# Four graph layers: POOL holds the second indirect DMA of a batch until the four of the batch ahead have landed

**Profiler page.** How to read it: one execution, slowest core, us unless ns; L and a number is a source line. 1 busy time by engine, 2 the same in 40 slices (tenths; PEclk the granted TensorE clock), 3 DMA queues, 4 the chain that set the end, 5 groups by cost and what they waited for, 6 DMA issues and landing times. The chain is left out here.

```text
span 7605.2 us, 89502 instructions
## 1 busy us (share of the span) xinstructions
PE 4139.3 (54%) x21338; PEld 3265.5 (43%) x21338; DVE 4005.8 (53%) x10248; ACT 1172.4 (15%) x2430; POOL 4927.0 (65%) x5229
## 2 busy tenths in 40 slices
PE   4233333257753666666388888844444435555557
PEld 4122222146642444455255555533333335555544
DVE  7555554589986545444755555541111125665555
ACT  2100000000003111111344444331111100000003
POOL 1677777334324777776577777737777777777751
PEclk7555555566556888887677777765555557778768
DMA  2466666423312555555122222313232323333340
GB/s 87 129 168 168 170 168 167 96 81 97 93 57 56 145 142 143 140 141 100 43 68 69 69 69 69 60 52 76 77 77 77 76 71 101 103 103 102 103 65 17
DMA packets 608363, 740.81 MB, mean 97 GB/s; under 512 B 124392, under 2 KB 435569, under 8 KB 607869
## 3 DMA queue, kind: packets, MB, share of 16 engines
q1 hardware_dynamic: 452094, 389.34, 19.3%
q0 software_dynamic: 155776, 345.75, 18.7%
HBM read 539.56 MB, written 198.34 MB: 97 GB/s over the span
## 5 line engine op out<-in xcount | busy, mean ns | idle before, releaser
L678 POOL DMA_INDIRECT e_ring<-table,gather_i x1760 | 1780.0, 1011 | 569.4 <-issue 534.7
L678 POOL DMA_INDIRECT at_ring<-keys_values,gather_i x880 | 929.0, 1056 | 328.8 <-issue 246.1
L1558 POOL DMA_INDIRECT rows_by_src<-rs_out,key x880 | 857.1, 974 | 325.6 <-issue 261.6
L678 POOL DMA_INDIRECT bw_ring_f<-table,gather_i x880 | 876.4, 996 | 274.2 <-issue 267.3
L777 PE MATMUL at_pq<-arena,at_hot_t 128*128 x2640 | 379.8, 293 | 881.8 <-DVE at_hot_t L788 881.6
L1533 PE MATMUL rs_ph<-nodes,rs_hot_t 128*128 x1760 | 451.2, 438 | 702.8 <-ACT rs_out L1545 650.8
L1249 PE MATMUL e_pa<-e_msg,e_hot 128*128 128x128 f32 x3520 | 634.4, 337 | 186.1 <-DVE e_msg L1293 178.4
L1533 PEld LDWEIGHTS rs_ph<-nodes,rs_hot_t 128*128 128x128 f32 x1760 | 388.5, 325 | 765.3 <-issue 765.2
L777 PEld LDWEIGHTS at_pq<-arena,at_hot_t 128*128 128x128 bf16 x2640 | 274.9, 104 | 986.9 <-issue 928.2
L1249 PEld LDWEIGHTS e_pa<-e_msg,e_hot 128*128 128x128 f32 x3520 | 562.2, 243 | 220.7 <-DVE e_msg L1293 212.0
L1522 DVE TENSOR_SCALAR rs_hot_t<-rs_rows,part 128x512 f32<-128x512 bf16 x220 | 116.7, 531 | 980.3 <-PE rs_ph L1533 963.9
(11 more groups left out here) (403 smaller groups left out, 8269.4 us busy)
## 6 DMA issues: line engine op xcount, KB each, us to landing
rows_by_src<-e_filler SPq DMA_DIRECT2D x220, 260.0 KB
bw_ring_r<-rows_by_src SPq DMA_DIRECT2D x220, 260.0 KB
edge_values<-at_ring SPq DMA_DIRECT2D x220, 256.0 KB, 3.1
as_ring<-edge_values SPq DMA_DIRECT2D x220, 256.0 KB, 2.6
at_rows<-local_rows SPq DMA_DIRECT2D x220, 128.0 KB, 4.3
e_rows<-local_rows SPq DMA_DIRECT2D x220, 128.0 KB
e_ring<-table,gather_i POOLq DMA_INDIRECT x1760
rs_rows<-local_rows SPq DMA_DIRECT2D x220, 128.0 KB, 3.3
```

What stands on the lines that cost most here:

```text
L678: pool.indirect_dma_start(ring[:, r, u, :], None, table, bass.IndirectOffsetOnAxis(index, 0)).then_inc(arrived[r], 16)
L1558: pool.indirect_dma_start(table, bass.IndirectOffsetOnAxis(place, 0), out[:, r, u, :], None, bounds_check=SLOTS - 1, oob_is_err=False).the ...
```

**Timings so far.**

- median of three executions: 7611.03 us
- the profiled execution, its own time / its span: 7606.92 us / 7605.2 us
- busy: POOL, PE, DVE, ACT: 4927.0, 4139.3, 4005.8, 1172.4 us
- POOL L678, scores (`at_ring`), 880 issues: 929.0 us busy, 328.8 us idle before them
- POOL L678, last sum (`bw_ring_f`), 880 issues: 876.4 us busy, 274.2 us idle before them
- DMA: hardware queue, software queue: 19.3% and 18.7% of 16 engines

**Computes.**

```python
def _L0_gnn_ref(...):            # attention, 8 heads
    ke = k[src] + e
    alpha = jnp.einsum('ehd,ehd->eh', q[dst], ke) / jnp.sqrt(d)
    ...
    agg = jax.ops.segment_sum(w[:, :, None] * (v[src] + e), dst, num_segments=n)
def _L1_gnn_ref(...):            # edge MLP
    h = jax.nn.relu(jnp.concatenate([x[src], x[dst], edge_attr], -1) @ W1.T + b1)
    agg = jax.ops.segment_sum(h @ W2.T + b2, dst, num_segments=x.shape[0])
def _L2_gnn_ref(...):            # filter
    W = ssp(edge_attr @ mlp_w0.T + mlp_b0) @ mlp_w2.T + mlp_b2
    agg = jax.ops.segment_sum(c[:, None] * (W * h1[src]), dst, num_segments=n)
def _L3_gnn_ref(...):            # means both ways, then a GRU cell
    a_in = _seg_mean(feat_in[src], dst, N)
    a_out = _seg_mean(feat_out[dst], src, N)
    h = _gru_cell(jnp.concatenate((a_in, a_out), axis=1), h, ...)
x = _layernorm(x + _L0_gnn_ref(...))   # and so on for the four layers
```

**Modification.** Before the second of the four indirect DMAs of a batch, POOL now waits until the semaphore of the batch ahead shows that all four of its transfers have landed. The first batch of a stage has no such wait. `gather_rows` serves four stages, the other place is the scatter. No instruction of work is added, moved or removed.

```diff
@@ gather_rows
         for u in range(U):
+            if u == 1 and k > 0:
+                pool.wait_ge(arrived[(k - 1) % R], 16 * U * ((k - 1) // R + 1))
             index = c.gather_i[:, k * U + u:k * U + u + 1]
             pool.indirect_dma_start(ring[:, r, u, :], None, table, bass.IndirectOffsetOnAxis(index, 0)).then_inc(arrived[r], 16)
@@ stage_rows_by_src
                 for u in range(U):
+                    if u == 1 and k > 0:
+                        pool.wait_ge(scattered[(k - 1) % R], 16 * U * ((k - 1) // R + 1))
                     place = c.key_i[:, k * U + u:k * U + u + 1]
                     pool.indirect_dma_start(table, bass.IndirectOffsetOnAxis(place, 0), out[:, r, u, :], None,
                                             bounds_check=SLOTS - 1, oob_is_err=False).then_inc(scattered[r], 16)
```

**Estimate beforehand.** POOL's chain of indirect-DMA issues was taken to set all five stages; an average delay of 0.58 us x 1,100 batches adds 640 us to 7,611 us, with nothing given back: 8,250 us predicted, 8 times in 10 between 7,940 and 8,560.

**Outcome.** The edit cost 11.6% of the run time.

The changed kernel takes 8489.06 us (8475.21 to 8495.68), the kernel before in the same sessions 7604.8 us (7598.09 to 7622.7). The ratio is 1.1157 with a 95% interval of 1.1144 to 1.1169: 884 us slower. The span of the profiled execution is 8510.6 us.

A forecast was written before the change was run, and what follows sets the result against it.

The forecast's parts named there:

- The direction: Whole kernel: the added wait makes it slower, chance 0.94; faster was given 0.02.
- lengthened one for one: All five stages: POOL sets the pace, so whatever holds it back lengthens the stage by as much; 1,100 batches.
- the landing comes 0.2 to 0.3 us after the present start, every time.: Second issue of each batch: the awaited landing comes 0.2 to 0.3 us after its present start, E + 1.55.
- 0.45 to 0.6 us a batch: Delay per batch if POOL still needs its 0.30 us gap after the landing, outside the scores and scatter.
- 0.6 to 0.85: Scores and scatter: estimated delay per batch in us, larger because they have more in flight.
- the forecast of 640 us: All five stages: average delay of 0.58 us x 1,100 batches, added on the path.
- its allowance for late landings: Upper end: if landings are late or waking POOL costs more than the gap, 0.85 us x 1,100 gives 8,550 us.
- They take nothing off POOL's chain.: PE, DVE and ACT already wait for POOL and take nothing off its chain, so nothing gives the time back.
- the gap of 0.30 us: Before POOL's held second issue: POOL still needs 0.30 us after the landing; if overlapped, only about 275 us is lost.
- The rival: Second issues: consumers' starts overstate the landing by 0.2 to 0.3 us, time stays 7,611 us; within 0.3% had chance 0.04.

**Why the time went up by 884 us, and where the prediction was off.**

**The main cause.** POOL issues every indirect DMA of the five stages, and its chain of issues sets their time. The change makes it wait, once in a batch, for the fourth transfer of the batch ahead, which had landed behind POOL's back until then. With E the end of that fourth issue, POOL used to start the second issue of the next batch at E + 1.55 us. The landings come at medians of E + 1.6 to E + 2.5, and POOL needs another 0.26 us to restart, 0.77 us in the scatter. The 1,095 waits cost 0.8 us a batch on the average (884 / 1,100). That it is the being held, and not the wait as such, is shown by the same waits put before the fourth issue, where POOL comes 2.5 us later: 7623.39 us against 7619.49, ratio 1.0008 (0.9996 to 1.0019). Only 30 of them held POOL there, for 47 us together.

**The direction, and the chain.** The prediction said that a stage is lengthened one for one by what holds POOL. This holds: over the five stages POOL's idle time before its issues grew by 993 us and its issues got 68 us shorter, and the stages took 924 us longer. With the wait in the scatter alone the kernel took 8028.71 us, 409 more than the kernel before, the scatter went to 1533 us, and the gather stages kept their times to within 3 us.

**The size: "the landing comes 0.2 to 0.3 us after the present start, every time."** This is the step that failed. It was read from two batches, one in the scores, where a consumer started at E + 1.84, and one in the first edge stage, where one started at E + 1.72. Both were of the early kind: the medians of these stages in the kernel before are E + 2.44 and E + 2.36 (batches 8 to 215). Over the whole first edge stage of the kernel before, the landing comes at E + 1.59 when the 128 KB load of the local rows is issued after E + 0.7, and at E + 2.9 to E + 3.0 when it is issued between E - 1.1 and E + 0.3. The prediction gave 0.45 to 0.6 us a batch to this stage and 0.6 to 0.85 to the scatter; they took 0.95 and 1.79. The second edge stage took 0.15, well under the 0.45 to 0.6 given. So the forecast of 640 us became 884, and 8,250 us became 8,489, inside the range of 7,940 to 8,560 and near its upper end. The range owed that to its allowance for late landings, whose cause it did not name, and in part to luck. Against the middle of the prediction's own figures the scatter took some 235 us more and the first edge stage some 95 more, and the second edge stage gave 80 back. (These figures average to 0.605 us and not to 0.58, which is 665 us and not 640.) The scores came out at 0.77 us, inside the 0.6 to 0.85 given, although the landing there was read too early, since their median landing moved from E + 2.44 to E + 2.02; why it moved was not tried.

**What makes the landings late.** In the scatter the landing was at a median of E + 1.43 before the change and is at E + 2.37 after it, so the wait is not only exposed to a latency, it makes that latency longer. The landing releases ACT, ACT releases PE, PE releases DVE's one-hot (the matrix by which PE picks rows), and the one-hot frees a buffer for the next row load. Once POOL waits for the landing too, all of this repeats with each batch, and the load falls 0.8 us before the end of the fourth issue nearly every time (189 of 208 batches). Holding that same load until a landing, about 2.2 us later against E, brought the landing to E + 1.32, the scatter from 1518.7 to 1293.5 us and the kernel to 8277.47 us. In the first edge stage leaving the row load out took the stage from 1342.6 to 1207.2 us; leaving out the four small loads of edge attributes instead gained nothing (1349.2 us), and neither did moving the 260 KB stores behind the stage (1345 us). So two row loads account for 225 + 135 = 360 of the 924 us, each measured by itself and not both together. What makes the landings of the scores and of the last sum late (E + 2.02 and E + 1.89 at the median) was not tried.

The Trainium skill, "DMA: Bandwidth & Descriptors", section "SWDGE vs HWDGE vs iDMA", says that queues fed by software and by hardware are served in turn within a DMA engine. The trace agrees as far as it goes: in the scatter, with the load in flight, the fourth transfer keeps the DMA engines busy by a share of 0.05 to 0.14 from E + 0.50 to E + 1.75, without it by 0.44 and 0.36 for half a microsecond. Why loads of one kind, 128 KB written from a few repeated rows, delay it and stores twice as large do not was not tried.

**"They take nothing off POOL's chain."** This missed too, the other way. The prediction took an issue for 0.94 to 0.97 us, but an issue takes longer beside some DVE instructions, and the pause changes which ones it meets. POOL's issues in the two edge stages took 1780.0 us before and 1686.5 after. In the second one the fourth issue of a batch took 1.31 us on the average before and 1.02 after. It used to overlap DVE's instruction on `e_soft` for 0.52 us, and after the change for 0.19 us (medians). This is why that stage paid only 33.5 us, though POOL's gap before the second issue grew from 0.30 to 0.72 us. In the scatter it went against the change: the fourth issue grew from 0.98 to 1.13 us on the average, some 35 us of that stage's 395, where DVE's one-hot used to start 0.44 us into the issue and now starts 0.18 us before it (medians). A long fourth issue of the second edge stage, beside `e_soft`, in the timeline of the kernel before:

```profile
4201.09 0.69 DVE L1299 SCALAR_TENSOR_TENSOR e_soft<-e_pos,e_tmp 128x512 f32<-128x512 f32 x1
4201.26 1.34 POOL L678 DMA_INDIRECT e_ring<-table,gather_i  x1 [0.30 <-issue]
...
4202.90 0.94 POOL L678 DMA_INDIRECT e_ring<-table,gather_i  x1 [0.30 <-issue]
```

The Trainium skill, "SBUF — State Buffer", section "SBUF: two separate sides", says that POOL cannot write descriptors while DVE runs an instruction of a 2-port mode, which takes the port pair that the two share. The overlapped issue of 1.34 us against 0.94 us agrees with that in kind; in which mode DVE's instruction ran, the trace does not show, so that the port pair is the reason is not shown either.

**The restart.** The prediction took the gap of 0.30 us for the time that POOL needs from the landing to its next issue. In the gathers it is 0.26 us; in the scatter it is 0.77 us (medians). The 0.5 us between them, times 219 waits, is 112 us of the scatter's 395, an estimate from these two medians. Beside each of the scatter's issues the trace has a register MOVE on POOL's queue that the gathers don't have; whether it is what costs the time was not tried.

**The rival.** The strongest way to no change was that the consumers' starts overstate the landing by 0.2 to 0.3 us. They overstate it by little: in the two batches that the prediction read the last landing events are at E + 1.83 and E + 1.65, against consumers' starts at E + 1.84 and E + 1.72. But a rival close to this one was there and went unsaid, since many landings do come before E + 1.55: four in ten in the second edge stage before the change, and six in ten in the scatter. Even these are not early enough. With the restart on top, a landing had to come by E + 1.29 in the gathers and by about E + 0.8 in the scatter, and the earliest were at E + 1.45 and E + 1.11.

**What to carry to other kernels.**

Before a wait on a transfer is added to the engine that sets the pace, work out for all batches (a batch is here the four transfers that share a semaphore) when the transfer lands against the moment at which the engine will ask; one or two rows mislead when the landing has two values. Moving the question is worth more than shortening the transfer: two issues later the same wait cost nothing that the total showed. A wait that ties the pace to a landing also ties every other transfer's start to it, so look at what will now be in flight beside it each time, and move that load.

**What the runs showed of the hardware.**

- An indirect DMA of 128 rows of 512 B shows on POOL for 0.94 us, and, as the fourth of its batch, lands 1.5 to 1.7 us after that record's end when little else is in flight (median 1.58 us in the second edge stage), so 2.5 us after its start; the scatter of 520 B rows lands 1.32 us after the end. The Trainium skill, "Perfetto Trace Analysis", section "DMA Instruction — SWDGE (GPSIMD)", says that such a record ends when the last descriptor is written and not when the data has moved. The trace agrees: the landing is 1.58 us behind the record's end. The Trainium skill, "DMA: Bandwidth & Descriptors", section "Anatomy of one DMA — SWDGE (gpsimd) path", puts a transfer at about 2.0 us plus its bytes over 436 GB/s, an estimate of 2.15 us for 64 KB; the measured 2.5 us is more, and is what holds here.
- A row load of 128 KB issued 1.1 to 0.4 us before the end of the fourth issue goes with a landing that is 1.1 to 1.4 us later, in the first edge stage (E + 2.96 against 1.59 before the change, E + 2.76 against 1.59 after) and in the scatter (E + 2.40 against 1.32). Issued in the last 0.4 us before that end it goes with 0.9 to 1.4 us in the first edge stage, but only 0.35 us in the scatter before the change.
- A wait that is already met costs POOL nothing that could be measured: with 1,065 of 1,095 waits met, the kernel took 1.0008 times the time of the kernel before (0.9996 to 1.0019). After a wait that holds it POOL's next record starts 0.26 us behind the landing, or 0.77 us in the scatter.
